# TensorE order in a two-block transformer: three of the four probability-times-v groups move from behind a part of the second MLP product to ahead of it

## The chip, the cores and the metric

The kernel runs on one NeuronCore of a Trainium2 chip. The metric is the device time of one execution, in microseconds. Smaller is better. A difference of about 0.5% (4.2 us) is what a measurement of this kernel can tell from no difference.

## The reference

Two transformer blocks run one after the other on x of shape (8 batches, 256 tokens, 288 features), with 16 heads of 18 features and an MLP that is 1152 wide. Both are modulated by a condition vector of each batch. Cut to what matters:

```python
# layer 0: layernorm, attention that mixes heads with tokens 16 apart by the reshape, exact gelu
x = x + gate_msa * _attention(_modulate(_layernorm(x), shift_msa, scale_msa), qkv_w, qkv_b, proj_w, proj_b)
x = x + gate_mlp * _mlp(_modulate(_layernorm(x), shift_mlp, scale_mlp), fc1_w, fc1_b, fc2_w, fc2_b)
# attention: softmax over scores, out = einsum(attn, v), out @ proj_w + proj_b
# layer 1: rmsnorm, q and k normalised head by head, softmax over the 256 tokens of a head, tanh gelu
h = modulate(rmsnorm(x, g1, D), scale_msa, shift_msa)
attn = softmax(einsum('bhqd,bhkd->bhqk', q, k)); o = einsum('bhqk,bhkd->bhqd', attn, v)
x = x + gate_msa * (o @ proj_w.T + proj_b)
x = x + gate_mlp * (gelu(h2 @ fc1_w.T + fc1_b) @ fc2_w.T + fc2_b)
```

## The kernel before

A unit is one batch of one layer: units 0 to 7 are the batches of layer 0, units 8 to 15 those of layer 1. The program is a software pipeline over steps n = -2 to 17, and in each step five units are at different stages: R = n + 2 (first norm, q, k and v), X = n + 1 (row maxima of the scores), S = n (scores, exponentials, probabilities times v), O = n - 1 (attention output, projection, second norm, first MLP product) and G = n - 2 (second MLP product and residual). Each engine has its own instruction stream, written out by hand in a function `step(n)` of that engine. All streams wait for each other by semaphores, and each stream runs strictly in the order in which it is written.

In TensorE's `step(n)`, with the line of each operation:

- `scores(S, k)` (L1278 in layer 0, L1286 in layer 1) fills two PSUM banks with one chunk of scores. Layer 0 has four chunks, issued at k = 0, 2, 4, 6, and layer 1 has eight. Each waits for ScalarE's exponential of the chunk before (`exps`, L627).
- `prob_v(S, g)` (L1309 in layer 0, L1316 in layer 1), four groups, is the probabilities times v. Each call is eight matmuls in the program and sixteen records in the trace. Group g waits for the exponentials of chunks that it needs. ScalarE copies each result to SBUF (`o_copy`, L632), and groups 2 and 3 wait for the copies of groups 0 and 1.
- `down(k)` calls `fc2(G, k // 4, k % 4)` (L1346, L1352): the second MLP product in eight parts of six to eight matmuls. Parts 0 to 3 belong to tokens 0 to 127 and parts 4 to 7 to tokens 128 to 255. Only the last part of each four raises `f2_ps`, for which VectorE's `mlp_gated` (L962) waits. GpSimd's `add_mlp` (L466) waits for that.
- `project(O, t)` (L1157 with wproj) is the output projection. VectorE's `gated` (L955) waits for it, and behind `gated` stand the statistics of the second norm (L828, L831), GpSimd's rstd (L450) and VectorE's `normalize` (L843, L846).
- `transpose_z(R, 0)` and `transpose_z(O, 1)` (L1118, L1122) transpose the normalised rows.
- After the last `prob_v` come `qk_block` or `qk_rows` and `values` (L1183, L1157 with wqkv), then `fc1(O, m)` (L1334), with `max_scores(X, k)` (L1239 in layer 0, L1247 in layer 1) in between. `max_scores(X, k)` waits for VectorE's maximum of the chunk before (`maxima`, L911 and L914).

On VectorE, the order behind the second `mlp_gated` is `h_hi(O, 1)` (L856, L859), in layer 0 also the second half of `order_k(X)` (L922), and then `maxima(X, 0)`. On GpSimd it is `add_mlp(G, 1)`, then `h_lo(O, 1)` (L455), for which the fifth matmul of `fc1(O, 0)` waits.

```python
                if is_unit(S):
                    prob_v(S, 0)          # behind chunk(3), down(3)
                ...
                    prob_v(S, 1)          # behind chunk(5), down(5)
                ...
                    prob_v(S, 2)          # behind chunk(7), down(7)
                if is_unit(S):
                    prob_v(S, 3)
```

Of the kernel before, what the change touches and what calls it, by code (L numbers as in the profile page):

```python
# [56 lines left out]
def is_unit(u):  # L57
    return 0 <= u < NU


def layer_of(u):
    return u // NB
# [36 lines left out]
def build(nc, A, out):  # L99
    with ExitStack() as ctx:  # L100
# [972 lines left out]
        def _(pe):  # L1073
# [282 lines left out]
            def step(n):  # L1356
                R, X, S, O, G = n + 2, n + 1, n, n - 1, n - 2
                late_heads = is_unit(X) and layer_of(X) == 1

                def chunk(k):  # L1360
                    if is_unit(S):
                        if layer_of(S) == 1:
                            scores(S, k)
                        elif k % 2 == 0:
                            scores(S, k // 2)

                def down(k):
                    if is_unit(G):
                        fc2(G, k // 4, k % 4)
# [3 lines left out]
                if late_heads:  # L1373
                    heads_transpose(X, 0)
                chunk(0)
                down(0)
                if is_unit(O):
                    o_transpose_back(O)
                if late_heads:
                    heads_transpose(X, 1)  # L1380
                chunk(1)
                down(1)
                if late_heads:
                    heads_transpose(X, 2)
                if is_unit(O):
                    project(O, 0)
                chunk(2)
                down(2)
                if is_unit(O):
                    project(O, 1)  # L1390
                chunk(3)
                down(3)
                if is_unit(S):
                    prob_v(S, 0)
                if is_unit(R):
                    if is_unit(O):
                        pe.wait_ge(gated_done, 2 * O + 2)
# [4 lines left out]
                down(4)  # L1402
                chunk(5)
                down(5)
                if is_unit(S):
                    prob_v(S, 1)
                if is_unit(O):
                    pe.wait_ge(gated_done, 2 * O + 2)
                    transpose_z(O, 1)
# [1 line left out]
                down(6)  # L1411
                chunk(7)
                down(7)
                if is_unit(S):
                    prob_v(S, 2)
                if is_unit(S):
                    prob_v(S, 3)
                front = n_front(R)
# [37 lines left out]
            for n in range(-2, NU + 2):  # L1456
                step(n)
# [69 lines left out]
```

## Time and profile before

| | us |
|---|---|
| median of 3 runs (lowest to highest) | 844.38 (841.57 to 846.53) |
| the profiled execution, its own time | 842.85 |
| its span in the profile | 840.6 |
| TensorE busy, matmul | 704.0 (84% of the span) |
| VectorE, ScalarE, GpSimd busy | 434.7, 409.4, 287.9 |
| mean granted TensorE clock | 0.916 of full |

The profiled execution is 2.25 us longer than its span, for what lies around the first and the last instruction, and 1.5 us shorter than the median. A timeline row is: start in us from the span's start, duration in us, engine, line, operation, output <- input, count of merged instructions, and in brackets the idle time before the first of them with what ended it.

### The profile page before, as it was taken

What the parts mean: (1) busy time and instruction counts of PE and PEld (TensorE: products, weight loads), DVE (VectorE), ACT (ScalarE), POOL (GpSimd) and SP (SyncE); (2) the same over time, 40 slices, a digit from 0 to 9 for tenths busy, and PEclk for the clock granted to TensorE, in tenths of its full rate; (3) what the DMA queues carried; (4) which work ended last, traced back from release to release, by engine and by line L of the source; (5) the groups of instructions that cost most, each with busy time, mean ns of one, the idle gap of its engine ahead of it and who ended that gap; (6) DMA issues with size and microseconds to landing.
All of it is one profiled execution on the core that took longest, in us unless ns stands there. A gap on an engine that the chain in (4) does not pass through costs nothing.

```text
span 840.6 us, 14631 instructions
## 1 busy us (share of the span) xinstructions
PE 704.0 (84%) x5592; PEld 583.4 (69%) x5592; DVE 434.7 (52%) x854; ACT 409.4 (49%) x703; POOL 287.9 (34%) x299
## 2 busy tenths in 40 slices
PE   3769667999999999689895878698989889898977
PEld 3638356988788888577673756577667676766767
DVE  4242354465747465466654647356566665545240
ACT  2212264465555565454463563564636465554622
POOL 4112023153433425334242351733416152322343
PEclk9955595699999999699998999899999999999989
DMA  6348434334444354403132251130313222130100
GB/s 185 87 83 240 116 96 83 81 72 102 89 108 96 84 117 84 110 14 115 22 85 77 98 141 52 49 95 2 102 41 81 61 71 59 32 97 3 43 19 17
DMA packets 110248, 67.45 MB, mean 80 GB/s; under 512 B 41242, under 2 KB 108042, under 8 KB 110180
## 3 DMA queue, kind: packets, MB, share of 16 engines
q1 hardware_dynamic: 109764, 66.27, 31.5%
q8 instruction: 44, 0.72, 0.4%
q10 hardware_dynamic: 416, 0.26, 0.1%
q14 instruction: 24, 0.20, 0.1%
HBM read 30.27 MB, written 7.11 MB: 44 GB/s over the span
## 4 chain that ended last, share of the span: by engine, by line
PE 43%; DVE 19%; ACT 10%; POOL 9%; SPq 8%; issue 8%; DMA 2%; ACTq 1%; POOLq 0%; DVEq 0%
DVE mx L914 8%; PE ps L1352 8%; PE ps L1157 7%; PE ps L1183 4%; PE ps L1334 3%; POOL g_lo L470 3%; SPq L341 3%; PE ps L1247 3%; PE ps L1316 3%; PE ps L1099 3%; SPq L325 3%; PE ps L1286 2%; POOL qk_row L478 2%; PE ps L1239 2%; DVE ss L876 2%
## 5 line engine op out<-in xcount | busy, mean ns | idle before, releaser
L470 POOL TENSOR_TENSOR g_lo<-g_y,g_hi 128x768 fp32r<-128x768 f32 x48 | 87.8, 1841 | 249.4 <-ACT g_hi L651 249.4
L1334 PE MATMUL ps<-hs,w 128*128 128x256 f32 (+1 forms) x1008 | 141.7, 293 | 8.1 <-ACT g_y L646 4.6
L1334 PEld LDWEIGHTS ps<-hs,w 128*128 128x128 f32 (+1 forms) x1008 | 127.1, 192 | 18.9 <-ACT g_y L646 8.3
L627 ACT ACTIVATE prob<-ps 128x1024 f32<-128x1024 f32 x96 | 98.4, 1025 | 69.9 <-PE ps L1278 37.6
L1352 PE MATMUL ps<-w,g_hi 128*128 128x288 f32 x576 | 126.7, 305 | 0.1
L1352 PEld LDWEIGHTS ps<-w,g_hi 128*128 128x128 f32 x576 | 95.4, 192 | 4.7 <-POOL g_lo L470 0.3
L914 DVE TENSOR_REDUCE mx<-ps 128x4 f32<-128x1024 f32 x64 | 78.4, 1225 | 38.2 <-PE ps L1247 38.2
L646 ACT ACTIVATE g_y<-ps 128x256 f32<-128x256 f32 x144 | 54.9, 382 | 86.7 <-PE ps L1334 70.0
L1352 PE MATMUL ps<-w,g_lo 128*128 128x288 f32 x288 | 89.3, 310 | 0.0
L1157 PE MATMUL ps<-wqkv,hs 128*128 128x288 f32 (+1 forms) x448 | 81.7, 331 | 8.1 <-DVE wqkv L788 8.1
L1157 PEld LDWEIGHTS ps<-wqkv,hs 128*128 128x128 f32 (+1 forms) x448 | 69.5, 211 | 16.9 <-issue 11.8
L455 POOL TENSOR_TENSOR hs<-y,hs 128x512 fp32r<-128x512 f32 x32 | 47.5, 1484 | 46.4 <-DVE hs L856 46.4
L574 ACT ACTIVATE y<-ps,mod 128x256 f32<-128x256 f32 (+1 forms) x96 | 46.6, 560 | 33.3 <-PE ps L1118 33.3
L1352 PEld LDWEIGHTS ps<-w,g_lo 128*128 128x128 f32 x288 | 55.4, 193 | 3.1
L586 ACT ACTIVATE qk_h<-ps,qk_gain 126x512 fp32r<-126x512 f32 (+1 forms) x48 | 29.5, 614 | 52.6 <-PE ps L1183 40.3
L1183 PE MATMUL ps<-hs,wqkv 128*126 128x256 f32 (+2 forms) x280 | 50.5, 337 | 4.3 <-DVE hs L856 3.6
L930 DVE RECIPROCAL rcp<-ps 128x16 f32<-128x16 f32 x32 | 8.3, 258 | 80.3 <-PE ps L1131 79.5
L911 DVE TENSOR_REDUCE mx<-ps 128x8 f32<-128x1024 f32 x32 | 39.0, 1218 | 19.6 <-PE ps L1239 19.5
L1183 PEld LDWEIGHTS ps<-hs,wqkv 128*126 128x126 f32 (+2 forms) x280 | 42.8, 221 | 8.9 <-DVE hs L856 4.5
L466 POOL TENSOR_TENSOR xr<-xr,res 128x288 f32<-128x288 f32 x32 | 30.2, 942 | 51.1 <-DVE res L962 51.1
L1247 PE MATMUL ps<-stack 62*128 62x256 f32 x256 | 32.2, 330 | 17.0 <-DVE mx L914 17.0
L1316 PE MATMUL ps<-prob,v_sb 128*32 128x256 f32 x512 | 34.9, 398 | 13.4 <-ACT prob L627 13.4
(132 smaller groups left out, 1165.9 us busy)
## 6 DMA issues: line engine op xcount, KB each, us to landing
stack<-qk_h SPq DMA_DIRECT2D x128, 126.0 KB
stack<-qk_l SPq DMA_DIRECT2D x64, 126.0 KB
w_raw<-in_w SPq DMA_DIRECT2D x6, 576.0 KB, 5.9
w_raw<-in_w SPq DMA_DIRECT2D x6, 432.0 KB, 5.2
xp<-in_x SPq DMA_DIRECT2D x16, 144.0 KB, 3.0
ada_w<-in_ada_w SPq DMA_DIRECT2D x8, 288.0 KB
stack<-qk_h SPq DMA_DIRECT2D x128, 18.0 KB
v_scratch<-qk_row SPq DMA_DIRECT2D x16, 144.0 KB, 2.8
```

The source lines that it names most:

```text
L455: pool.tensor_tensor(hs[:, phase, 3:5, :], y[:, 0:2, :], hs[:, phase, 0:2, :].bitcast(F32), ALU.subtract).then_inc(lo_done, 1)
L470: pool.tensor_tensor(g_lo[:, 3 * j:3 * j + 3, :], g_y[:, (u + j) % 2, :, :], g_hi[:, 3 * j:3 * j + 3, :].bitcast(F32), ALU.subtract).then_ ...
L574: act.activation(y[0:rows, blk, :], src, ACT.Identity, bias=mod[0:rows, layer_of(u), 2 * phase, blk, b:b + 1], scale=mod[0:rows, layer_of( ...
L627: act.activation(prob[:, at:at + 2, :], ps[:, S0:S1 + 1, :], ACT.Exp).then_inc(exp_done, 1)
L646: act.activation(g_y[:, (u + m // 3) % 2, m % 3, :], ps[:, (W0, W1)[m % 2], 0:TOK], func).then_inc(gelu_done, 1)
L914: dve.tensor_reduce(to, src.rearrange("p a (c t) -> p a c t", c=NT), AX.X, ALU.max).then_inc(mx_done, 1)
L1157: ins = pe.matmul(ps[:, bank, 0:D], hs[0:rows, k, a, t * P:(t + 1) * P], w[0:rows, b, cols], start=(n == 0), stop=(n == len(PASSES) - 1))
L1183: ins = pe.matmul(to, wqkv[0:rows, b, lo:hi], hs[0:rows, 0, a, :], start=(n == 0), stop=(n == len(PASSES) - 1))
L1247: ins = pe.matmul(ps[:, (M0, M1)[half], t * TOK:(t + 1) * TOK], stack[rows, par, 0, k * TOK + t * P:k * TOK + (t + 1) * P], stack[rows, pa ...
L1316: ins = pe.matmul(ps[32 * j:32 * j + 32, bank, at:at + TOK], v_sb[:, par, t * H + h, :], prob[:, (base + h) % RING, t * TOK:(t + 1) * TOK] ...
L1334: ins = pe.matmul(ps[:, (W0, W1)[m % 2], 0:TOK], w1[0:rows, b, m * P:(m + 1) * P], hs[0:rows, 1, a, :], start=(n == 0), stop=(n == len(PAS ...
L1352: ins = pe.matmul(ps[:, (W0, W1)[t], 0:D], g[:, m, t * P:(t + 1) * P], w2[:, w, m, :], start=False, stop=(n == 26))
```

## The change

Three of the four calls of `prob_v` move into TensorE's `chunk(k)`, so that each is issued right behind a chunk of scores. In layer 0, groups 0, 1 and 2 follow the chunks that are issued at k = 2, 4 and 6. In layer 1 they follow chunks 3, 5 and 7. Group 3 stays where it was, and no wait is added or removed.

```diff
@@ def chunk(k) in TensorE's step(n)
+
                     if is_unit(S):
                         if layer_of(S) == 1:
                             scores(S, k)
+                            if k in (3, 5, 7):
+                                prob_v(S, (k - 3) // 2)
                         elif k % 2 == 0:
                             scores(S, k // 2)
+                            if k >= 2:
+                                prob_v(S, k // 2 - 1)
@@ in the body of step(n)
                 chunk(3)
                 down(3)
-                if is_unit(S):
-                    prob_v(S, 0)
@@
                 chunk(5)
                 down(5)
-                if is_unit(S):
-                    prob_v(S, 1)
@@
                 chunk(7)
                 down(7)
-                if is_unit(S):
-                    prob_v(S, 2)
                 if is_unit(S):
                     prob_v(S, 3)
```

The streams of the other four engines stay as they were. On TensorE rows move in step 1 and in steps 2 to 15.

**First place.** TensorE in a step of layer 0, around the second half of the projection (L1157). Before:

```order
L1352 MATMUL ps<-w,g_lo 128x288
L1157 MATMUL ps<-wproj,hs 128x288 x7
L1352 MATMUL ps<-w,g_hi 128x288 x2
L1352 MATMUL ps<-w,g_lo 128x288
L1352 MATMUL ps<-w,g_hi 128x288 x2
L1352 MATMUL ps<-w,g_lo 128x288
L1309 MATMUL ps<-prob,v_sb 32x16x8 [waits v_done,exp_done,v_in0,orow_done]
L1309 MATMUL ps<-prob,v_sb 32x16x8 x7
L1118 MATMUL ps<-ident,z 128x128 [waits y_done,z_done,gated_done]
```

Now, from the chunk of scores (L1278) to the projection:

```order
L1278 MATMUL ps<-stack 128x128 x7
L1309 MATMUL ps<-prob,v_sb 32x16x8 [waits v_done,exp_done,v_in0,orow_done]
L1309 MATMUL ps<-prob,v_sb 32x16x8 x7
L1352 MATMUL ps<-w,g_lo 128x288
L1352 MATMUL ps<-w,g_hi 128x288 x2
L1352 MATMUL ps<-w,g_lo 128x288
L1352 MATMUL ps<-w,g_hi 128x288 [waits glo_done]
L1352 MATMUL ps<-w,g_hi 128x288
L1352 MATMUL ps<-w,g_lo 128x288
L1157 MATMUL ps<-wproj,hs 128x288 x7
```

Group 0 of the probabilities times v has moved from behind `down(3)` to ahead of `down(2)`, and so to ahead of `project(O, 1)`.

**Second place.** TensorE at the end of the attention part of a step of layer 1, from the last chunk of scores (L1286) on. Before:

```order
L1286 MATMUL ps<-stack 128x256 [waits exp_done]
L1286 MATMUL ps<-stack 128x256 x3
L1352 MATMUL ps<-w,g_hi 128x288 x2
L1352 MATMUL ps<-w,g_lo 128x288
L1352 MATMUL ps<-w,g_hi 128x288 x2
L1352 MATMUL ps<-w,g_lo 128x288
L1316 MATMUL ps<-prob,v_sb 32x256 [waits exp_done,osb_done]
L1316 MATMUL ps<-prob,v_sb 32x256 x7
L1316 MATMUL ps<-prob,v_sb 32x256 [waits exp_done,osb_done]
L1316 MATMUL ps<-prob,v_sb 32x256 x7
```

Now:

```order
L1286 MATMUL ps<-stack 128x256 [waits exp_done]
L1286 MATMUL ps<-stack 128x256 x3
L1316 MATMUL ps<-prob,v_sb 32x256 [waits exp_done,osb_done]
L1316 MATMUL ps<-prob,v_sb 32x256 x7
L1352 MATMUL ps<-w,g_hi 128x288 x2
L1352 MATMUL ps<-w,g_lo 128x288
L1352 MATMUL ps<-w,g_hi 128x288 x2
L1352 MATMUL ps<-w,g_lo 128x288
L1316 MATMUL ps<-prob,v_sb 32x256 [waits exp_done,osb_done]
L1316 MATMUL ps<-prob,v_sb 32x256 x7
```

Group 2 now stands ahead of `down(7)`, whose last matmul raises `f2_ps`, and groups 2 and 3 are no longer one run. In layer 0 the same happens around `down(6)` and `down(7)`.

## Rows read from the trace of the kernel before

**Rows 1.** The page: busy time of the engines, and the chain that ended last, by line.
```profile
PE 704.0 (84%) x5592; PEld 583.4 (69%) x5592; DVE 434.7 (52%) x854; ACT 409.4 (49%) x703; POOL 287.9 (34%) x299
DVE mx L914 8%; PE ps L1352 8%; PE ps L1157 7%; PE ps L1183 4%; PE ps L1334 3%; POOL g_lo L470 3%; SPq L341 3%; PE ps L1247 3%; PE ps L1316 3%; PE ps L1099 3%; SPq L325 3%; PE ps L1286 2%; POOL qk_row L478 2%; PE ps L1239 2%; DVE ss L876 2%
```

**Rows 2.** Windows: stretch, its length, busy time of PE, PEld, DVE, ACT, POOL, then clock.
```profile
225.60:263.09 37.49, 35.54 (x342) 31.87 (x338) 22.50 (x41) 21.69 (x39) 13.76 (x14) 1.00 0.44 96
610.05:657.70 47.65, 42.94 (x343) 33.62 (x343) 29.07 (x58) 26.62 (x47) 17.24 (x22) 1.00 0.23 62
382.00:385.40 3.40, 3.40 (x15) 3.40 (x16) 1.58 (x4) 1.00 (x1) 1.25 (x2) 0.54 0.57 151
```

**Rows 3.** Timeline of PE, step 4 (layer 0).
```profile
252.22 1.09 PE L1157 MATMUL ps<-wproj,hs 128*128 128x288 f32 x7
...
258.20 0.65 PE L1309 MATMUL ps<-prob,v_sb 128*32 128x128 f32 x16
258.77 0.66 PE L1118 MATMUL ps<-ident,z 128*128 128x128 f32 x4
...
262.08 1.08 PE L1309 MATMUL ps<-prob,v_sb 128*32 128x128 f32 x32
263.09 1.10 PE L1183 MATMUL ps<-hs,wqkv 128*126 128x256 f32 x7
...
267.08 0.66 PE L1239 MATMUL ps<-stack 62*128 62x128 f32 x8 [1.29 <-DVE mx L911]
```

**Rows 4.** Timeline of DVE, the same step.
```profile
253.65 0.44 DVE L955 TENSOR_TENSOR res<-ps,gate_a 128x288 f32<-128x288 f32 x1
...
256.76 1.76 DVE L843 TENSOR_SCALAR z<-xr,mv,rstd 128x256 f32<-128x256 f32 x4 [0.70 <-POOL rstd L450]
...
262.19 0.46 DVE L962 TENSOR_TENSOR res<-ps,gate_m 128x288 f32<-128x288 f32 x1 [0.95 <-PE ps L1352]
...
265.81 1.21 DVE L911 TENSOR_REDUCE mx<-ps 128x8 f32<-128x1024 f32 x1
```

**Rows 5.** Timeline of PE, step 12 (layer 1).
```profile
649.78 1.07 PE L1316 MATMUL ps<-prob,v_sb 128*32 128x256 f32 x16
650.78 0.66 PE L1118 MATMUL ps<-ident,z 128*128 128x128 f32 x4
...
654.64 2.00 PE L1316 MATMUL ps<-prob,v_sb 128*32 128x256 f32 x32
656.57 1.20 PE L1157 MATMUL ps<-wqkv,hs 128*128 128x288 f32 x7
```

**Rows 6.** Timeline of DVE, the same step.
```profile
658.24 1.23 DVE L914 TENSOR_REDUCE mx<-ps 128x4 f32<-128x1024 f32 x1 [1.62 <-PE ps L1247]
```

**Rows 7.** Timeline of PE, `fc1(O, 0)` in steps 14 and 15.
```profile
751.84 0.62 PE L1334 MATMUL ps<-hs,w 128*128 128x256 f32 x3 [0.50 <-POOL hs L455]
...
790.78 0.39 PE L1334 MATMUL ps<-hs,w 128*128 128x256 f32 x1 [0.50 <-POOL hs L455]
```

**Rows 8.** Timeline of POOL, step 14.
```profile
749.31 1.05 POOL L466 TENSOR_TENSOR xr<-xr,res 128x288 f32<-128x288 f32 x1 [6.61 <-DVE res L962]
```

**Rows 9.** Timeline of PE, the long waits of steps 6 and 8.
```profile
346.31 0.58 PE L1157 MATMUL ps<-wqkv,hs 128*128 128x288 f32 x1 [8.14 <-DVE wqkv L788]
...
450.30 0.66 PE L1316 MATMUL ps<-prob,v_sb 128*32 128x256 f32 x4 [8.49 <-ACT prob L627]
```

**Rows 10.** Timeline of ACT, step 6.
```profile
340.24 0.92 ACT L551 ACTIVATE wqkv<-wqkv_raw 128x864 fp32r<-128x864 f32 x1 [2.58 <-DMA wqkv_raw<-in_wqkv]
```

**Rows 11.** Timeline of POOL, step 1.
```profile
136.50 1.56 POOL L462 TENSOR_TENSOR xr<-xr,res 128x288 f32<-128x288 f32 x2 [4.68 <-DMA xr<-in_x]
```

**Rows 12.** Timeline of PEld (weight loads) within one `down` part of step 12.
```profile
641.37 0.32 PEld L1352 LDWEIGHTS ps<-w,g_hi 128*128 128x128 f32 x2
641.64 0.19 PEld L1352 LDWEIGHTS ps<-w,g_lo 128*128 128x128 f32 x1
```

**Rows 13.** The page: what ScalarE's copies of the products waited for.
```profile
L632 ACT ACTIVATE o_sb<-ps 128x256 f32<-128x256 f32 x64 | 24.5, 383 | 37.1 <-PE ps L1309 20.4 <-PE ps L1316 16.5
```

## The prediction

> **What bounds the kernel now.** I read the page first. TensorE is busy for 704.0 of 840.6 us, and the chain that ended last goes mostly through TensorE's lines, with VectorE's maxima (L914) as its largest single line at 8% [rows 1]. I then read one step of each layer by windows. A step of layer 0 takes 37.49 us with TensorE busy for 35.54, a step of layer 1 takes 47.65 with 42.94 [rows 2]. No other engine comes near that. So TensorE's stream sets the pace, and a change of its order costs or gains only through its waits and through what its results trigger elsewhere. The reader should look in the timeline for TensorE rows with an idle time in brackets and ask what ended it.
>
> The moved groups were never what a wait was for in the steady steps: they stand without idle time in front of them [rows 3, 5]. Both before and after, each of them lies between the same two chunks of scores. The change therefore moves no exponential and no copy that a chunk waits for. What it moves is `down`. Of the work between two chunks, `prob_v` now comes first and `down` second, and so the last `down` part of each four ends later by one `prob_v`. That part releases VectorE's `mlp_gated`. In layer 0 `project(O, 1)` ends later too.
>
> **Sizes.** A group of layer 0 takes 0.57 us to the next operation (258.20 to 258.77), a group of layer 1 takes 1.00 (649.78 to 650.78) [rows 3, 5]. Back to back, groups 2 and 3 take 1.01 in layer 0 (262.08 to 263.09) and 1.93 in layer 1 (654.64 to 656.57). Split, they take 1.14 and 2.00. The new boundary costs 0.13 or 0.07 us of TensorE's time.
>
> **Step 1.** Only group 0 and the projection change places. The residual sum behind the projection waits there for a DMA of xr, with 4.68 us of idle time [rows 11]. The later projection disappears behind that: 0. Without that cover it would cost up to one group at half clock, some 1.1 us.
>
> **Layer 0, group 2 (steps 2 to 5).** `mlp_gated` waited 0.95 us for `f2_ps` and started at 262.19. Behind it VectorE works without a gap up to the maximum at 265.81, and TensorE's second `max_scores` waits 1.29 us for that maximum, at 267.08 [rows 3, 4]. So the end of `down(7)` sets that wait. It comes 0.57 us later, the maximum too, and the wait grows from 1.29 to 1.86. The boundary's 0.13 lies inside that wait. In steps 2, 3 and 4 this counts: 3 x 0.57 = 1.71 us. In step 5 it counts 0, because step 6 then stands 8.14 us for VectorE's part of the new wqkv [rows 9], which hangs on a load: ScalarE waited 2.58 us for the DMA [rows 10]. That load is issued at the end of a run of stack copies that starts from `qk_high` of step 5, ahead of the grown wait. If that cover were thinner than 0.57, step 5 would cost 0.57 as well. Step 6 costs 0 for the same reason.
>
> **Layer 0, group 0 (steps 2 to 5, and 7).** The projection starts at 252.22 and runs 1.09 us, to 253.31. It would now end at 253.88. `gated` started at 253.65 without idle time, so it is late by 0.2 to 0.3, and the second normalize, now 256.76 to 258.52, by as much [rows 3, 4]. `transpose_z(O, 1)` stood at 258.77, 0.25 behind it. Lower bound 0 (the slack holds), upper bound 0.57 (all of it arrives). I take 0.12, since 0.27 of delay and some 0.1 of signalling stand against 0.25 of slack. Four steps: 0.48 us. In step 7 the stretch is at a granted clock of 0.54 [rows 2], so its group takes longer. I take 0.2, and 0.13 for the boundary: 0.33.
>
> **Layer 1, steps 8 and 9.** TensorE waits 8.49 us for the last exponential in step 8, ahead of group 3 [rows 9], and also long in step 9. Group 2 was and stays ahead of that wait: 0.
>
> **Layer 1, steps 10 to 13.** `f2_ps` comes 1.00 us later. VectorE's first maximum of the step had 1.62 us of idle time in front of it, ended by TensorE's own `max_scores` [rows 6]. So 0.62 are left and nothing arrives. What is left is the boundary: 4 x 0.07 = 0.28 us.
>
> At this boundary I weigh a rule against the trace. Within `down`, two weight loads of full rows take 0.32 together and one takes 0.19, so a load starts every 0.13 us under running matmuls, and the boundary costs the 0.07 above [rows 12, 5]. The Trainium skill (TensorE: Matmul & The Clock Gate, Part 3: Packing small matmuls — row/col tiling) says that a weight load overlaps with matmuls in flight only when the two use different row groups. By that, each new boundary would expose one load of 0.19 us: five boundaries in steps 7 and 10 to 13 would cost 0.95 instead of 0.41, and the sum would be 5.3. The trace has full-row loads overlapping, so I stay with the rows.
>
> **Steps 14 and 15.** There is no unit R, and `fc1(O, 0)` follows group 3 at once. It already waits 0.50 us for GpSimd's `h_lo` in both steps [rows 7]. GpSimd's residual sum in front of `h_lo` had waited 6.61 us for `mlp_gated` [rows 8], which waits for `f2_ps`. So the later `down(7)` arrives in full: 2 x 1.00 = 2.00 us, less 0.04 for rounding in the 0.50. I take 1.96. Behind them nothing is idle long enough to give it back.
>
> **Sum.** 0 + 1.71 + 0.48 + 0.33 + 0.28 + 1.96 = 4.76, say 4.7 us. The profiled execution would go from 842.85 to 847.6. It was 1.5 below the median of 844.38, and against the median the forecast is **849.1 us**, 0.56% slower.
>
> **Rivals.**
>
> *The delays are absorbed.* The idle times of 1.29 and 0.50 could be shorter chains than I read, with another input of the same wait (the ordering copies on ScalarE, `hi_done`) just as late. For it: all the other waits on this path are covered. Against it: VectorE has no gap between 262.19 and the maximum, and the idle time before L962 ends with TensorE. It leaves the boundaries and a part of the rest, some 1.2 us: 845.6.
>
> *The clock falls.* Longer idle times of TensorE lie in steps 2 to 4 (1.86) and 14, 15 (1.50). Between 382.0 and 385.4 the granted clock is 0.54, close to the lower level of 1.2 GHz, for 3.4 us, shortly after a step with several waits [rows 2]. One such stretch costs half its length, 1.7 us, if it falls on matmuls. Against it: the waits of 1.29 left the clock at 1.00 in step 4 [rows 2]. With two stretches: 849.1 + 3.4 = 852.5. The Trainium skill (the same page, Why this matters for your kernels) advises against idle gaps between bursts of matmuls, since the clock falls after them. By that the five grown waits could each cost it, though it was not seen at 1.29 us.
>
> *Faster.* ScalarE's copies of the groups waited 37.1 us for TensorE in all [rows 13]. With the groups earlier, ScalarE gets rid of the copies sooner, and what follows on it (the activation table, `qk_high`, the exponentials) can start earlier. It decides if TensorE's waits end with ScalarE. It would then give back about 0.4 us in each of 14 steps, 5.6 in all, less the 2 us of the last two steps: 840.8. Against it: every chunk keeps its neighbours, the exponentials start when their chunk ends, and ScalarE is busy only 49% [rows 1].
>
> That the change does not do what it says is excluded by the order of TensorE: groups 0 to 2 do stand ahead of `down`.
>
> **How the numbers follow.** Forecast 0.50, absorbed 0.29, clock 0.14, faster 0.07. The forecast's own range is 847.2 (no wait at `transpose_z`, the boundaries free) to 851.0 (0.57 in step 5 and larger waits at `transpose_z`). For 8 in 10 the range reaches from 844.6, which holds most of the absorbed case, to 853.0 with the clock case. The bounds of 0.5% are 840.2 and 848.6. The forecast lies above the upper one for 0.42 of its 0.50, the clock case wholly: slower 0.56. The rest of the forecast, the absorbed case and half of the third rival are within: 0.40. Faster by more than 0.5%: 0.04.
>
> **What would show it.** TensorE's idle time at the second `max_scores` of steps 2 to 4 should be about 1.9 instead of 1.29, with `mlp_gated` 0.57 later against the last chunk of scores. At `fc1` in steps 14 and 15 it should be 1.5 instead of 0.50. The idle time in front of the first L914 maximum should shrink to about 0.6 in steps 10 to 13, with the waits behind it unchanged. The 8.14 us of step 6 should shrink by some 0.6. A short new wait should stand at `transpose_z(O, 1)` in layer 0. I am wrong if the first two do not grow, if a step of layer 1 (47.65 us) changes by more than 0.3, or if the copies' earlier start shortens any wait for an exponential.

## The result and the profile after

Over four executions the changed kernel took 855.1 us (852.12 to 859.25), against 842.98 (840.67 to 846.53) of the kernel before on the same chip. The ratio is 1.0144, with a 95% interval of 1.0087 to 1.0202. It is 12 us slower. Ratios here and below are worked out over the executions and not from the two medians, so they can differ a little from the medians' quotient. One execution each of delay2 and of only_g2l0 was in a slower state and is left out of them. The forecast had the sign but less than half of the size, and its range ended at 853.0.

The page of the changed kernel, from the profiled execution (858.05 us, one of the slower two of the four), starts so:

```profile
span 855.8 us, 14631 instructions
PE 722.6 (84%) x5592; PEld 599.9 (70%) x5592; DVE 436.3 (51%) x854; ACT 407.0 (48%) x703; POOL 287.1 (34%) x299
PE 51%; DVE 19%; POOL 9%; ACT 9%; issue 8%; SPq 3%; DMA 1%; ACTq 1%; POOLq 0%; DVEq 0%
```

The span grew by 15.2 us, and TensorE's busy time by 18.6, with the same 5592 matmul records [rows 1]. The other engines' busy time hardly moved. No work was added, so the same matmuls ran slower. To see where, I cut both traces at the same eight points of TensorE's stream: the second block of maxima scores of steps 2 and 5, the wait of step 6 for wqkv, the second maxima block of steps 10 and 13, and `fc1` of steps 14 and 15. Windows of the kernel before (stretch, its length, busy time of PE, PEld, DVE, ACT and POOL, then the granted clock):

```profile
0.00:192.12 192.12, 142.34 (x992) 116.79 (x992) 82.21 (x188) 70.70 (x115) 49.74 (x48) 0.76 0.49 116
192.12:304.60 112.48, 106.63 (x1012) 95.61 (x1013) 66.97 (x120) 65.05 (x115) 41.28 (x39) 1.00 0.45 96
304.60:346.31 41.71, 32.91 (x316) 29.61 (x316) 19.55 (x37) 22.01 (x40) 16.10 (x15) 0.93 0.47 107
346.31:564.43 218.12, 180.18 (x1381) 145.99 (x1381) 124.09 (x237) 111.65 (x195) 84.21 (x89) 0.92 0.27 75
564.43:706.94 142.51, 128.44 (x1024) 100.86 (x1024) 87.21 (x174) 79.87 (x139) 51.83 (x63) 1.00 0.22 62
706.94:751.84 44.90, 39.92 (x322) 31.30 (x322) 24.40 (x47) 24.82 (x42) 14.49 (x16) 1.00 0.19 52
751.84:790.78 38.94, 34.54 (x283) 26.37 (x284) 19.85 (x29) 20.43 (x33) 11.63 (x12) 1.00 0.11 28
790.78:840.60 49.82, 39.06 (x268) 36.83 (x268) 10.39 (x23) 14.87 (x31) 18.64 (x17) 0.92 0.09 26
```

And of the changed kernel, cut at the same events:

```profile
0.00:194.23 194.23, 147.27 (x991) 120.40 (x991) 82.16 (x189) 70.56 (x115) 49.65 (x48) 0.74 0.48 115
194.23:317.24 123.01, 115.65 (x1011) 103.95 (x1012) 67.88 (x121) 64.44 (x114) 40.80 (x39) 0.92 0.40 88
317.24:359.51 42.27, 36.02 (x315) 32.36 (x316) 19.97 (x37) 21.71 (x39) 16.01 (x15) 0.92 0.48 106
359.51:575.84 216.33, 178.48 (x1381) 144.65 (x1382) 124.02 (x237) 110.99 (x195) 84.12 (x89) 0.91 0.27 75
575.84:717.68 141.84, 127.76 (x1024) 100.67 (x1024) 87.38 (x174) 79.41 (x139) 51.77 (x63) 1.00 0.22 62
717.68:763.45 45.77, 39.94 (x321) 31.26 (x321) 24.52 (x47) 24.77 (x42) 14.46 (x16) 1.00 0.21 55
763.45:805.99 42.54, 38.49 (x284) 29.85 (x284) 19.92 (x29) 20.33 (x32) 11.61 (x12) 0.88 0.08 22
805.99:855.80 49.81, 39.01 (x268) 36.79 (x268) 10.40 (x23) 14.83 (x30) 18.67 (x17) 0.92 0.08 26
```

Line by line the lengths differ by +2.1, **+10.5**, +0.6, -1.8, -0.7, +0.9, **+3.6** and 0, together 15.2. The two large ones are those in which the clock column fell, from 1.00 to 0.92 and from 1.00 to 0.88. In the steady steps of layer 0 it is the same thing every time. A step takes 41.0 us instead of 37.5, with 38.55 us busy instead of 35.54 for the same instructions [rows 2]. The windows of step 4, the whole step, the stretch up to the wait and the stretch behind it:

```profile
235.23:276.23 41.00, 38.55 (x337) 34.64 (x337) 22.63 (x41) 21.48 (x38) 13.60 (x13) 0.92 0.40 88
...
261.00:276.23 15.23, 13.43 (x144) 11.53 (x142) 11.50 (x23) 9.63 (x16) 6.76 (x8) 1.00 0.36 71
276.23:285.00 8.77, 8.77 (x51) 8.28 (x51) 4.19 (x5) 1.57 (x3) 0.00 (x0) 0.61 0.51 125
```

Up to 276.23 the granted clock is 1.00, that is 2.4 GHz. Over the 8.77 us behind it the mean is 0.61, that is mostly the lower level, 1.2 GHz. What stands at 276.23 is the wait that the prediction watched. TensorE's timeline of this step, to be held against [rows 3]:

```profile
264.46 0.65 PE L1309 MATMUL ps<-prob,v_sb 128*32 128x128 f32 x16
265.03 0.40 PE L1346 MATMUL ps<-b,ones_r 128*128 128x288 f32 x1
267.53 0.63 PE L1118 MATMUL ps<-ident,z 128*128 128x128 f32 x4 [0.24 <-DVE z L843]
...
268.89 0.64 PE L1309 MATMUL ps<-prob,v_sb 128*32 128x128 f32 x16
271.37 0.65 PE L1309 MATMUL ps<-prob,v_sb 128*32 128x128 f32 x16
...
276.23 0.66 PE L1239 MATMUL ps<-stack 62*128 62x128 f32 x8 [1.56 <-DVE mx L911]
```

And VectorE's, to be held against [rows 4]:

```profile
271.48 0.46 DVE L962 TENSOR_TENSOR res<-ps,gate_m 128x288 f32<-128x288 f32 x1 [1.45 <-PE ps L1352]
...
273.38 1.66 DVE L922 CAST stack<-stack 128x1024 fp32r<-128x1024 f32 x1
274.97 1.21 DVE L911 TENSOR_REDUCE mx<-ps 128x8 f32<-128x1024 f32 x1
```

Group 2 (268.89) now stands ahead of the last MLP part. That part ends later, `mlp_gated` waits 1.45 us instead of 0.95, and the wait of 1.29 has become 1.56. A second, small wait of 0.24 stands at the transposes of z. At the other end, `fc1` of steps 14 and 15 waits 1.32 us instead of 0.50 [rows 7], and step 6 waits less for its weights [rows 9]:

```profile
359.51 1.78 PE L1157 MATMUL ps<-wqkv,hs 128*128 128x288 f32 x6 [5.35 <-DVE wqkv L788]
...
763.45 0.62 PE L1334 MATMUL ps<-hs,w 128*128 128x256 f32 x3 [1.32 <-POOL hs L455]
...
805.99 1.22 PE L1334 MATMUL ps<-hs,w 128*128 128x256 f32 x8 [1.32 <-POOL hs L455]
```

So the waits grew where they were expected. The time came from what followed them. Whether the grown wait brings the clock down, or the new order of the matmuls, or both stand side by side by chance, the two traces alone can't say.

### The profile page after: what moved, and what is told of

Its sections match the earlier page's. It is cut to its first block, busy times and chain, and to the rows that moved or that the text cites. A ratio compares the mean times of both kernels' runs of the same rounds, so it can differ in the third digit from the quotient of the medians.

```text
span 855.8 us, 14631 instructions
## 1 busy us (share of the span) xinstructions
PE 722.6 (84%) x5592; PEld 599.9 (70%) x5592; DVE 436.3 (51%) x854; ACT 407.0 (48%) x703; POOL 287.1 (34%) x299
## 4 chain that ended last, share of the span: by engine, by line
PE 51%; DVE 19%; POOL 9%; ACT 9%; issue 8%; SPq 3%; DMA 1%; ACTq 1%; POOLq 0%; DVEq 0%
PE ps L1352 9%; PE ps L1157 8%; DVE mx L914 7%; PE ps L1183 5%; PE ps L1334 5%; POOL g_lo L470 3%; PE ps L1316 3%; PE ps L1247 3%; PE ps L1099 3%; PE ps L1239 3%; PE ps L1286 2%; POOL qk_row L478 2%; ACT prob L627 2%; DVE ss L876 2%; PE ps L1118 2%
## 5 line engine op out<-in xcount | busy, mean ns | idle before, releaser
L1334 PE MATMUL ps<-hs,w 128*128 128x256 f32 (+1 forms) x1008 | 144.8, 297 | 9.6 <-ACT g_y L646 4.3
L1334 PEld LDWEIGHTS ps<-hs,w 128*128 128x128 f32 (+1 forms) x1008 | 129.8, 196 | 21.0 <-ACT g_y L646 8.8
L1352 PEld LDWEIGHTS ps<-w,g_hi 128*128 128x128 f32 x576 | 94.9, 191 | 11.3 <-issue 9.9
L1157 PE MATMUL ps<-wqkv,hs 128*128 128x288 f32 (+1 forms) x448 | 84.5, 339 | 5.3 <-DVE wqkv L788 5.3
L1157 PEld LDWEIGHTS ps<-wqkv,hs 128*128 128x128 f32 (+1 forms) x448 | 72.4, 220 | 14.3 <-issue 9.3
L1183 PE MATMUL ps<-hs,wqkv 128*126 128x256 f32 (+2 forms) x280 | 59.6, 381 | 4.3 <-DVE hs L856 3.6
L455 POOL TENSOR_TENSOR hs<-y,hs 128x512 fp32r<-128x512 f32 x32 | 47.5, 1484 | 45.4 <-DVE hs L856 45.4
L586 ACT ACTIVATE qk_h<-ps,qk_gain 126x512 fp32r<-126x512 f32 (+1 forms) x48 | 29.5, 615 | 65.4 <-PE ps L1183 53.3
L1183 PEld LDWEIGHTS ps<-hs,wqkv 128*126 128x126 f32 (+2 forms) x280 | 50.9, 261 | 9.3 <-DVE hs L856 4.5
L962 DVE TENSOR_TENSOR res<-ps,gate_m 128x288 f32<-128x288 f32 x32 | 14.6, 456 | 66.1 <-PE ps L1352 66.1
L867 DVE SCALAR_TENSOR_TENSOR qk_l<-ps,qk_gain,qk_h 126x512 fp32r<-126x512 f32 (+1 forms) x48 | 31.4, 657 | 32.5 <-ACT qk_h L586 31.7
```

What stands on the lines that cost most here:

```text
L455: pool.tensor_tensor(hs[:, phase, 3:5, :], y[:, 0:2, :], hs[:, phase, 0:2, :].bitcast(F32), ALU.subtract).then_inc(lo_done, 1)
L867: dve.scalar_tensor_tensor(out=qk_l[0:rows, at], in0=ps[0:rows, bank, 0:cols], scalar=qk_gain[0:rows, layer_of(u), part:part + 1], in1=qk_ ...
L1157: ins = pe.matmul(ps[:, bank, 0:D], hs[0:rows, k, a, t * P:(t + 1) * P], w[0:rows, b, cols], start=(n == 0), stop=(n == len(PASSES) - 1))
L1183: ins = pe.matmul(to, wqkv[0:rows, b, lo:hi], hs[0:rows, 0, a, :], start=(n == 0), stop=(n == len(PASSES) - 1))
L1334: ins = pe.matmul(ps[:, (W0, W1)[m % 2], 0:TOK], w1[0:rows, b, m * P:(m + 1) * P], hs[0:rows, 1, a, :], start=(n == 0), stop=(n == len(PAS ...
L1352: ins = pe.matmul(ps[:, (W0, W1)[t], 0:D], g[:, m, t * P:(t + 1) * P], w2[:, w, m, :], start=False, stop=(n == 26))
```

## The experiments

All ratios are to the kernel before, measured on the same chip. Theory C, later W, says that TensorE's idle time at these waits brings its clock down. The rivals: the chains alone (S), the order of the matmuls (O), the small new wait (T).

### In which layer, and which group

**only_l0** and **only_l1** move the three groups in one layer only.

```diff
-                if is_unit(S):
+                if is_unit(S) and 0 not in ((0, 1, 2), ())[layer_of(S)]:
                     prob_v(S, 0)
```

(The same for groups 1 and 2, with the insertion in `chunk` for the same groups and layer; in only_l1 the tuples change places.)

> The kernel before with the three groups moved in layer 0 alone (units 0 to 7), layer 1 as before. Theory C (the clock): the changed kernel's loss of 12 us is mostly layer 0, where each of steps 2 to 5 gets one stretch of 6.8 us at half clock behind the grown wait; this kernel then keeps the period of 41.0 us in steps 2 to 5 (before 37.5) and is about 10 us slower than before (some 14 us from these four steps, less what the wait of step 6 takes up). Rival S (the chains alone, as the prediction summed them): 1.71 + 0.48, about 2.2 us slower, with periods of about 38. Rival P (the whole kernel's clock shifts with anything, wherever the edit is): the half-clock stretches would appear in layer 1 too.

Measured: 852.25 us against 841.25, ratio 1.0136 (1.0080 to 1.0192). The waits at L1239 are 1.56 to 1.58 us, and two of the three periods measured are 41.03 us at a clock of 0.92. The first, with 42.52, has a longer stretch (0.88). Theory C holds: layer 0 alone carries most of the loss.

> The kernel before with the three groups moved in layer 1 alone. Theory C: layer 0 stays at full clock with 37.5 us a step; layer 1 costs its 2 x 0.8 us at fc1 in steps 14 and 15 and the half-clock stretch of 10.2 us in step 14 (some 4 us), less 0.2 us in each of steps 10 to 13: about 4 us slower, between 1 and 5. Rival S: 2.2 us slower and no new half-clock stretch. If layer 1 holds most of the loss (8 us or more), theory C has the wrong place.

Measured: 844.28 us, ratio 1.0030 (0.9994 to 1.0067). Layer 0 keeps its 37.48 us at full clock. From `fc1` of step 14 to that of step 15 it takes 42.27 us instead of 38.94, and this window shows ten of them at half clock:

```profile
752.00:762.00 10.00, 10.00 (x45) 8.16 (x45) 5.23 (x5) 2.27 (x5) 1.82 (x1) 0.50 0.11 31
```

**g2l0_back** is the changed kernel with group 2 of layer 0 alone put back behind `down(7)`. **only_g2l0** is its counterpart, the kernel before with that group alone moved.

```diff
                         elif k % 2 == 0:
                             scores(S, k // 2)
-                            if k >= 2:
+                            if k >= 2 and k // 2 - 1 in (0, 1):
                                 prob_v(S, k // 2 - 1)
```

> The changed kernel with one group put back: group 2 of layer 0 stands behind the last MLP part again, groups 0 and 1 of layer 0 and all of layer 1 stay moved. Theory C with the wait at the second block of maxima scores as its cause: that wait returns to 1.29 us, the clock stays at 1.00 in steps 2 to 5, the period returns to about 37.7, and about 8 us of the 12 come back. Rival T (the new wait of 0.24 us in front of the transposes of z is what tips the clock): the stretches at half clock stay, the period stays near 41, and at most 1.2 us come back. Rival S: 1.7 us come back.

Measured: 846.27 us, ratio 1.0052 (1.0020 to 1.0085). The wait is back at 1.26 to 1.29 us while the 0.24 at the transposes stays in every step, and two of the three periods are 37.62 and 37.63 us at a clock of 1.00. The first is not. Behind a wait of 1.26 us it has a fall:

```profile
192.31:231.44 39.13, 36.95 (x337) 33.33 (x337) 22.70 (x40) 21.46 (x39) 13.71 (x13) 0.96 0.41 92
```

So waits of this length were borne in most steps, not in all. One group, put ahead of 1.9 us of MLP matmuls or behind them, makes 0.9% of the 1.4%. Rival T falls. At `fc1` of steps 14 and 15 this kernel waits 1.32 us, as the changed one does, and the clock did not fall there:

```profile
755.99:795.75 39.76, 34.52 (x283) 26.31 (x283) 19.92 (x29) 20.32 (x32) 11.59 (x12) 1.00 0.08 25
```

> The kernel before with group 2 of layer 0 moved alone, the counterpart of g2l0_back. Theory W: wait of 1.56 us without the 0.24 at the transposes of z; the clock falls in steps 2 to 5 in most executions, ratio 1.007 to 1.012. Rival T (it takes both waits together): the clock falls in one step at most, ratio 1.002.

Measured: 849.36 us, ratio 1.0086 (1.0054 to 1.0118). Theory W holds here too: the waits are 1.58 us, there is none at the transposes of z in these steps, and all three periods are alike:

```profile
192.46:233.36 40.90, 38.66 (x338) 34.65 (x338) 22.52 (x41) 21.72 (x38) 13.61 (x13) 0.92 0.40 88
233.36:274.26 40.90, 38.66 (x338) 34.65 (x338) 22.51 (x41) 21.72 (x38) 13.61 (x13) 0.92 0.38 88
274.26:315.17 40.91, 38.66 (x338) 34.66 (x339) 22.52 (x41) 21.72 (x38) 13.59 (x13) 0.92 0.40 88
```

### A longer wait with the old order

Three kernels lengthen VectorE's chain behind the last MLP part and leave TensorE's order alone.

```diff
+        pad = sb("pad", [P, 288])
...
                 if is_unit(X) and layer_of(X) == 0:
                     order_k(X, 1)
+                    if is_unit(G):
+                        dve.memset(pad[:, :], 0.0)
```

In **delay** the memset stands ahead of `order_k(X, 1)`, in **delay2** behind it as shown, and in **delay576** it has 576 columns.

> The kernel before with TensorE's order untouched and one memset of 288 columns more on VectorE (some 0.3 us), ahead of the second half of the ordering copy of k in the steps of layer 0, that is in the chain that ends the wait of 1.29 us. The memset writes a tile of its own that nothing reads. Theory C: the wait grows to about 1.6 us as in the changed kernel, and with it the clock falls in steps 2 to 5 without any group moved: about 10 us slower, periods near 41. Rival S: 0.3 us for each of three steps, about 1 us slower, periods of 37.8. Rival O (the clock falls because of the order of the matmuls, not of the wait): also about 1 us slower, clock at 1.00.

Measured: 840.82 us, ratio 0.9984 (0.9954 to 1.0014). This tested nothing: the wait stayed at 1.26 to 1.28 us. The ordering copy, 1.66 us long in its old place (264.23 to 265.89 in step 4 of the kernel before), ran in 1.26 behind the memset. The section on the hardware has a likely reason.

> The kernel before with TensorE's order untouched and the memset of 288 columns (0.30 us) now directly ahead of the first maximum of a layer-0 step, behind the ordering copy; in the run 'delay' the copy ran in 1.26 instead of 1.66 us behind the memset, so that the wait stayed at 1.26 to 1.28 and nothing was tested. The memset writes a tile that nothing reads. Theory W (the length of this one wait tips the clock): the wait is 1.56 to 1.60 us, the clock falls in steps 2 to 5, periods near 41, about 10 us slower. Rival S: 3 x 0.3, 1 us slower, clock 1.00 in these steps. Rival O (the order of the matmuls tips it, not the wait): 1 us slower too.

Measured: 846.95 us, ratio 1.0062 (1.0028 to 1.0096), with waits of 1.51 to 1.54 us. This is neither theory in full. Of the three periods that I measured in the profiled execution, two kept the clock at 1.00, and one fell:

```profile
191.10:228.83 37.73, 35.53 (x337) 31.86 (x337) 22.55 (x42) 21.69 (x38) 13.75 (x13) 1.00 0.42 96
228.83:266.53 37.70, 35.56 (x337) 31.87 (x337) 22.52 (x42) 21.69 (x38) 13.73 (x13) 1.00 0.42 96
266.53:307.19 40.66, 38.45 (x337) 34.60 (x338) 22.88 (x42) 21.69 (x38) 13.72 (x13) 0.92 0.37 89
```

The chain costs the 0.2 us of the first two lines. The fall costs 3 us at a time, and the spread of the times suggests that it comes in some executions more often than in others. Of the eleven that are compared, the shortest has 838.73 us at a mean clock of 0.919, the longest 851.03 at 0.903.

> As delay2, with a memset of 576 columns (0.54 us in the trace of before) ahead of the first maximum. In delay2 the wait was 1.51 to 1.54 us, one step of four had a stretch at half clock in the profiled run, and the runs spread from 838.7 to 851.4. Theory W: with a wait of 1.8 us the clock falls in every one of steps 2 to 5 and in every run, periods of 41.0, ratio 1.010 to 1.014, though TensorE's order is that of before. Rival O: 3 x 0.54 = 1.6 us slower, ratio 1.002, or as delay2 at most (1.006).

Measured: 852.17 us over six executions, ratio 1.0116 (1.0071 to 1.0161), waits of 1.84 and 1.85 us. With TensorE's order untouched, this costs nearly as much as the change did in layer 0, and six times what its own memsets add up to. In the profiled execution, the shortest of the six with 847.81 us, the first two periods stayed at 38.05 us and a clock of 1.00, the third had 41.06 and 0.92. The size is as theory W expected, "in every one of steps 2 to 5" is not. Rival O falls as an explanation of the loss, since no matmul has moved.

### The wait filled, or made shorter

**fill_after** is the changed kernel with eight matmuls that nobody needs in the wait. **fill_before** puts the same eight into the kernel before, as a control. **fill_l1** and **fill_both** add seven of that sort ahead of the wait in `fc1` in steps 14 and 15, the first to only_l1, the second to fill_after.

```diff
+                    if i in chunks and chunks.index(i) == 1 and layer_of(X) == 0 and is_unit(G):
+                        pe.wait_ge(f2g_done, 2 * G + 2)
+                        lo, hi = COL_BLOCKS[0]
+                        for r in range(8):
+                            pe.matmul(ps[0:hi - lo, W0, 0:TOK], wqkv[:, 0, lo:hi], hs[:, 0, 0, :], start=True, stop=True)
                     if i in chunks:
                         max_scores(X, chunks.index(i))
```

```diff
                     if m == 0 and n == 4:
+                        if u in (13, 14):
+                            pe.wait_ge(f2g_done, 2 * u)
+                            for r in range(7):
+                                pe.matmul(ps[:, W1, 0:TOK], w1[:, 0, 0:P], hs[:, 1, 0, :], start=True, stop=True)
                         h_low_ready(u, 1)
```

> The changed kernel with eight matmuls whose result nothing reads (the first block of qk once more, into a free bank) right ahead of the second block of maxima scores in steps 2 to 6, in the place of most of the wait. Nothing is left out and no wait is shortened for anyone else: TensorE works for 1.2 us where it stood idle for 1.56. Theory W (the idle time tips the clock): the clock stays at 1.00 in steps 2 to 5, the periods fall from 41.0 to about 38.1, and the time from 855 to 845, ratio 1.004 instead of 1.0144. Rival O (the changed order of the matmuls tips it) and rival S (the time lies in the chains): periods of 41, ratio 1.014.

Measured: 847.06 us against 842.55, ratio 1.0059 (1.0024 to 1.0094), where the changed kernel had 1.0144. TensorE's timeline, and the windows of three periods:

```profile
264.65 1.10 PE L1446 MATMUL ps<-hs,wqkv 128*126 128x256 f32 x8
266.38 0.66 PE L1239 MATMUL ps<-stack 62*128 62x128 f32 x8 [0.62 <-DVE mx L911]
```

```profile
190.25:228.29 38.04, 36.55 (x346) 32.78 (x347) 22.27 (x41) 21.48 (x38) 13.78 (x13) 1.00 0.44 95
228.29:266.38 38.09, 36.55 (x345) 32.79 (x346) 22.57 (x41) 21.48 (x38) 13.64 (x13) 1.00 0.43 95
266.38:304.43 38.05, 36.54 (x345) 32.77 (x345) 22.71 (x41) 21.48 (x38) 13.64 (x13) 1.00 0.44 95
```

TensorE does one microsecond more work in a step and the step is 2.9 us shorter, 38.05 instead of 41.0. The order is the changed one, and the maximum comes when it came. This is the experiment that decides for layer 0, and in fill_both below the three periods are 38.04 to 38.06 us at 1.00 again. It also gives the price of the chain alone: 38.06 (the mean of the three) - 37.49 = 0.57 us a step.

> Control: the kernel before with the eight matmuls in its wait of 1.29 us. If filling as such changed something else (heat, ports, the maximum's own time), it would show here. Theory W: the clock was at 1.00 in these steps anyway, so nothing changes: 0.999 to 1.001, at most 0.1 us a step more where the filling ends after the maximum.

Measured: 842.30 us, ratio 0.9994 (0.9967 to 1.0021), periods of 37.49 and 37.48 us, with 0.34 us of idle time left. Where the clock does not fall, filling changes nothing.

> The changed kernel with both fillings: the eight idle-time matmuls of fill_after in steps 2 to 6, and seven more (a first pass of fc1 once more, into a free bank) in front of the wait of fc1 for h_lo in steps 14 and 15. Theory W: beyond fill_after (1.0059) the half-clock stretch of 10.2 us in step 14 goes too. What is left are the chains alone: 3 x 0.6 in layer 0, 1.6 at fc1, less 0.8 in layer 1, some 2.6 us: ratio 1.002 to 1.004. If the stretch of step 14 stays, or the time stays at 1.006, the second place is not settled by its idle time.

Measured: 845.56 us against 841.50, ratio 1.0035 (1.0010 to 1.0059). That is within what was expected, 1.002 to 1.004. `fc1` is idle for 0.50 us in both steps, and from `fc1` of step 14 to that of step 15 (39.77 us) the clock is at 1.00. Later in step 15 it is below 1.00 in this kernel too, as in the changed one (0.93 and 0.94 on the way to the next `fc1`).

> The kernel only_l1 (groups moved in layer 1 alone, 1.003) with the seven matmuls at fc1 in steps 14 and 15. Theory W: no half-clock stretch in step 14, fc1's idle time below 0.4 us, step 14 some 3 us shorter than in only_l1: ratio 0.999 to 1.001 (the chain's 1.6 less the 0.8 of the steady steps). Rival: 1.003 as only_l1.

Measured: 843.16 us, ratio 1.0016 (0.9987 to 1.0044). From `fc1` to `fc1` it takes 39.79 us at a clock of 1.00, against 42.27 at 0.88 in only_l1. The wait left is 0.50, a little more than expected, and so is the ratio, but its interval holds 1.000 as well as only_l1's 1.0030. The trace does not decide it either. Five kernels have the unfilled wait of 1.32 us at `fc1` of step 14. The clock fell behind it in three of their traces (the changed kernel, only_l1 and fill_after) and not in two (g2l0_back above, and early_after with 39.77 us at 1.00). With one trace of fill_l1 and one of fill_both, both without the fall, it is likely but not shown that the filling kept the clock up here.

**early_after** and **early_before** shorten the wait instead. On VectorE the second half of the ordering copy moves up, right behind the first.

```diff
                     order_k(X, 0)
+                    order_k(X, 1)
                 if is_unit(G):
                     mlp_gated(G, 1)
                 ...
-                if is_unit(X) and layer_of(X) == 0:
-                    order_k(X, 1)
```

> The changed kernel, with the second half of VectorE's ordering copy of k put right behind the first half, ahead of mlp_gated. VectorE stands idle there for 1.45 us (0.95 before), and the chain behind the last MLP part gets shorter by the copy's 1.66 us. TensorE's order is the changed one. Theory W: the wait of 1.56 us at the second block of maxima scores shrinks below 0.2, the clock stays at 1.00 in steps 2 to 5, periods of about 36.4 instead of 41.0, and the time is 14 to 16 us less than the changed kernel's, some 840. Rival O: the wait goes, the clock still falls, and 4 to 5 us come back, some 850.

Measured: 843.88 us against 840.81, ratio 1.0023 (0.9997 to 1.0049), so about 10 us less than the changed kernel, where 14 to 16 were expected, with TensorE's order unchanged. The clock is at 1.00 in all three periods of layer 0 that I measured. They are 37.23, 37.22 and 38.74 us long, not 36.4. The wait of 1.56 has become two of 0.29 and 0.42, not one below 0.2:

```profile
269.41 0.66 PE L1238 MATMUL ps<-stack 62*128 62x128 f32 x8 [0.29 <-DVE mx L911]
270.01 1.91 PE L1182 MATMUL ps<-hs,wqkv 128*126 128x256 f32 x14
272.34 0.66 PE L1238 MATMUL ps<-stack 62*128 62x128 f32 x8 [0.42 <-DVE mx L911]
```

The third period has a wait of 1.75 us at the transposes of z, because GpSimd's residual sum stood 3.31 us for the load of xr. The wait is longer than 1.56, and the clock stayed at 1.00:

```profile
300.71 0.63 PE L1117 MATMUL ps<-ident,z 128*128 128x128 f32 x4 [1.75 <-DVE z L843]
```

> The kernel before with the same move of the ordering copy. Both theories: the waits of 1.29 us in steps 2 to 5 go, three of them count (behind the fourth stands the wait for the new wqkv): 3.9 us less, about 837, ratio 0.995. If the copy at its new place waits for GpSimd or stands in the way of mlp_gated, less than 2 us come back.

Measured: 840.92 us against 840.81, ratio 0.9984 (0.9965 to 1.0003). It did not give 3.9 us. Two of the three periods are 37.08 and 37.09 instead of 37.49, 0.4 less, and the third is 37.56. The wait of 1.29 has become 0.31 and 0.56. Behind the first maximum VectorE now waits 1.08 us for ScalarE's `qk_h` (L586) before `qk_low`, with the second maximum queued behind that. So another chain ends only 0.4 us ahead of the one that I shortened.

### Two small gains

**l1_g01** moves groups 0 and 1 in layer 1 alone (the tuples of only_l0 read `((), (0, 1))`), and **early_l1g01** adds the early copy.

> The kernel before with groups 0 and 1 moved in layer 1 alone; group 2 stays behind the last MLP part in both layers. In the changed kernel, layer-1 steps came out 0.2 us shorter each, which I read as 0.14 less for each of groups 0 and 1 and 0.08 more for group 2. By that reading: 0.28 us less in each of steps 8 to 15, about 2 us in all, fc1's wait stays at 0.50 and no half-clock stretch in step 14: 0.997 to 0.999. Rival: the 0.2 came from something else, and the time is that of before to 0.1%.

Measured: 839.88 us against 840.81, ratio 0.9981 (0.9954 to 1.0008). The `fc1` wait is 0.50 us as before. The ratio is where it was expected, but not told apart from 1. The expectation had no fall in step 14. There was a short one, 6 us at a mean of 0.75 behind a wait of 1.52 us for a DMA, and from `fc1` to `fc1` it took 40.33 us instead of 38.94.

> The two small gains together, on the kernel before: the ordering copy right behind its first half (early_before, 0.9984) and groups 0 and 1 moved in layer 1 alone (l1_g01, 0.9981). If they add up: 0.9965, about 838. If the clock's stretches decide more than the 0.4 us per step that the copy gives, it comes out at 0.998 to 1.000.

Measured: 841.52 us against 842.55, ratio 0.9981 (0.9951 to 1.0012). They don't add up visibly. No kernel of this study is faster than the one before by more than the measurement can tell.

## Why the prediction was wrong

**The step that failed** is the clock rival. I gave it a chance of 0.14 and two stretches, 3.4 us. In the trace it is a stretch in each of the four steps 2 to 5 and another in step 14. The sum itself put the clock at nothing. The argument against a fall was that waits of 1.29 us had left the clock at 1.00 in step 4. That is true, but it says only that 1.29 was borne there. It does not say that 1.86, the forecast's own number, would be too. I had worked out a wait longer than any that the clock was seen to bear in a steady step, and kept the clock as it was. The price of one stretch was off as well: 1.7 us by the half of 3.4, while a step lost 41.0 - 38.05 = 2.95 us in layer 0, and 42.27 - 39.79 = 2.5 us in step 14. Three counted steps at 2.95 and one at 2.5 make 11.3 of the 15.2 us between the two profiled executions. In the trace 1.56 us of idle time stand in front of the fall, and 0.62 with no fall once it was filled. The prediction took from the Trainium skill (TensorE: Matmul & The Clock Gate, Why this matters for your kernels) the advice to leave no idle gaps between bursts of matmuls. That advice is meant for gaps longer than the grown waits, and by it they would have cost no fall. Here the clock fell behind 1.56 us, and the measurement decides.

**Layer 0, group 2.** The mechanism was right: the later `down(7)`, `mlp_gated`, the maximum, the wait. `mlp_gated` starts 3.18 us behind the last chunk of scores instead of 2.61 (271.48 - 268.30 against 262.19 - 259.58), later by the 0.57 of the forecast. The size of the wait was wrong, 1.56 instead of 1.86. With the boundary's 0.13 inside the wait, the prediction's own figures would have given 1.73. Between the end of `down(7)` and the second maxima block TensorE now does one group less (pair and boundary, 1.01 - 0.57 = 0.44 us, not 0.57), and VectorE's chain from `mlp_gated` to that block is 4.75 us instead of 4.89 (276.23 - 271.48 against 267.08 - 262.19). 1.29 + 0.44 - 0.14 = 1.59.

**Layer 0, group 0.** The small wait at `transpose_z(O, 1)` came, with 0.24 us instead of 0.12. Both terms together were 0.57 + 0.12 = 0.69 us a step. At full clock they measured 0.57. The sum of the steady step was 0.12 too high.

**Ahead of step 2's wait** (step 1 and most of step 2) 2.1 us were added, against 0 and 0.69 forecast, at a mean clock of 0.74 instead of 0.76. These stretches have long waits and half-clock parts in both kernels, and their lengths differ between executions. I did not take them apart.

**Step 6** took up the loss of step 5 as predicted, and more: its wait went from 8.14 to 5.35 us, since it took up the half-clock stretch as well.

**Steps 6 to 9, behind that wait,** were forecast at +0.33 us, all of it in step 7, and came out 1.8 us shorter. The first part alone, from the wait to the next long one at `fc1` (L1334), took 16.70 us at a clock of 0.70 instead of 18.78 at 0.60. What a group or a boundary costs in step 7 can't be read beside such differences, so the term of 0.33 is neither confirmed nor refuted.

**Layer 1, steps 10 to 13.** The first maximum's idle time was 0.69, forecast 0.6. But a step became 0.22 us shorter (three periods: 142.51 to 141.84), not 0.07 longer. The boundary of group 2 costs 0.08, forecast 0.07 (from the seventh chunk to `values`, 4.98 to 5.06 us). What I missed is that groups 0 and 1 exchange a neighbour too. In front of the transposes now stands an MLP matmul and no longer a group, and each of these two stretches got 0.14 us shorter (595.66 to 598.89 before, 607.03 to 610.12 after, for the first). By the rule of the Trainium skill (TensorE: Matmul & The Clock Gate, Part 3: Packing small matmuls — row/col tiling), that a weight load overlaps with matmuls in flight only when their row groups differ, the boundary would have exposed a load of 0.19 us. The measured 0.08 does not agree with that.

**Steps 14 and 15.** The wait at `fc1` grew by 0.82, not by 1.00, to 1.32: 1.64 us for both steps, forecast 1.96. At full clock the step grew by the same 0.82 (38.94 to 39.76 us in g2l0_back).

**Sum of the chains.** fill_both, in which the clock stays up in layer 0 and at `fc1`, has a ratio of 1.0035, which is 2.9 us (0.8 to 5.0). The chains were forecast at 4.7, and the terms above, as measured, make 3 x 0.57 + 1.64 - 0.9 = 2.5. So the chains were forecast some 2 us too high, and three quarters of the loss, which the sum had at nothing, lay outside of them. The "absorbed" rival did not happen, since the waits grew. Nor did "faster": the two long waits for an exponential were 8.49 and 4.94 us before and 8.70 and 4.94 after. Two short ones of 0.54 and 1.39 us came out as none and 0.50, but in step 0, where TensorE's order is the same in both kernels.

**What stays open.** The length of one wait does not decide alone. With 1.26 us the clock fell in one step of g2l0_back, and with 1.75 it did not fall in early_after. With 1.32 it fell behind `fc1` of step 14 in three of five traces, and in the changed kernel not behind that of step 15. With 1.51 to 1.54 it fell in one of the three measured periods of delay2, with 1.85 in one of three of delay576, and with 1.56 to 1.58 in all nine of the changed kernel, only_l0 and only_g2l0. So the experiments show that, in the steady steps of layer 0, the fall goes with this idle time and not with the order of the matmuls. They do not give a length at which it comes. I did not settle what else than this idle time counts, nor how far the place of the wait in the execution matters.

## What to carry to other kernels

- A wait of the engine that sets the pace is priced twice: by its length, and by what the clock does behind it. Where a change makes such a wait longer than any that the trace shows at full clock, the clock's fall belongs in the forecast with a real chance, at the price of a stretch per occurrence and in every step that repeats the pattern.
- To move a product ahead of the last part of another is not free when the other's result starts a chain. Ask which of the two somebody waits for, and issue that first.
- To tell an idle time from an order as the cause, fill the idle time with work nobody needs, and lengthen it with the order untouched. With a control in the kernel before, that takes three kernels. Where the fall comes only in some executions, as at `fc1` here, one trace of the filled kernel does not show that the filling prevented it.

## What the runs showed of the hardware

- Work for nothing can pay: 8 matmuls more in each of five steps made the changed kernel 0.85% faster (1.0144 to 1.0059, each against the kernel before).
- VectorE's ordering copy of 128x1024 takes 1.66 us while GpSimd's `h_lo` (L455, 1.46 us) runs, and 0.85 in its first half, beside which GpSimd works only at the beginning. Behind the memset of delay it took 1.26 and ended at the same distance from `h_lo`. In early_before both halves together took 1.45. It looks as if the copy stood still until GpSimd was done. The Trainium skill (Trainium Architecture — The Big Picture, What this means for kernel authors) says that VectorE and GpSimd share a port pair under an exclusive lock, and these rows agree. VectorE in delay, and GpSimd beside it:

```profile
264.77 1.46 POOL L456 TENSOR_TENSOR hs<-y,hs 128x512 fp32r<-128x512 f32 x1
...
265.21 0.30 DVE L1007 MEMSET pad<- 128x288 f32 x1
265.52 1.26 DVE L923 CAST stack<-stack 128x1024 fp32r<-128x1024 f32 x1
266.70 1.21 DVE L912 TENSOR_REDUCE mx<-ps 128x8 f32<-128x1024 f32 x1
```

- Executions of one kernel scatter. The eleven of delay2 that are compared spread over 1.5%, with a mean clock of 0.919 at the shortest and 0.903 at the longest, the 12 of early_before, whose longest wait in these steps is 0.56 us, over 0.6%. The kernel before itself spread over 1.3% in 35 executions, so that grown waits can't be the only source.
